# Expert blocks of a fused attention and expert layer, dispatched in two phases

### Which function is being tuned?

```python
h = h + attention(layernorm(h))              # 12 heads of 64
xf = layernorm(h)
router_logits = xf @ Wr.T                    # 8 experts
topk_vals, topk_idx = top_k(router_logits, 2)
routing_weights = softmax(topk_vals)
expert_out[e] = gelu(xf @ Wi[e].T + bi[e]) @ Wo[e].T + bo[e]      # 192 -> 768 -> 192
h = h + sum_k routing_weights[k] * expert_out[topk_idx[k]]
```

### What was edited?

The blocks run in two phases. The first ten blocks are blocks that rows of batches 0 to 6 fill completely (there are always at least ten). Their table is made from the counts after batch 6 in three parts (`head_counts`, `head_experts`, `head_rows`), inside the last pairs of batch 7's attention; batch 6's masks and rank move from pair 5 to pair 4 there. Batch 7's routing is spread over the first six blocks' steps on PE, ACT and DVE; PE writes its products to `sbank[2:4]` rather than to the shared banks. The table of the other blocks (`blocks_done`, `rest_counts`, `rest_rows`) excludes those already done. Padding is written from SyncE's queue alone, behind the rows of block 7; GpSimd scatters batch 7's rows between two loads of weights. The row loads of blocks 0 and 1 wait for the first table and batches 0 to 6; from block 10 on they wait for the second table, all rows and the padding. The load of `wd` is released in pair 3 of the last batch, after the last projection, not at the start of pair 4. There are still 31 blocks.

```diff
+FIRST = 10
 # SyncE
             sp.wait_ge(r_blk, 1)
+            sp.wait_ge(s_scat, 16 * 2 * MT * (B - 1))
+            for u in range(2):
+                load_rows(u, u)
             sp.wait_ge(h_done, B * MT)
             sp.dma_start(out[0:NTOK, :]..., h[:]).then_inc(h_out, 16)
+            for n in range(FIRST - 2):
+                load_next(n, n % 2)
+                if n == 5:
+                    sp.wait_ge(s_rpad, 16)
+                    sp.wait_ge(r_end, 1)
+                    for e in range(E):
+                        pad_region(e)
+            sp.wait_ge(r_blk, 2)
             sp.wait_ge(s_xginit, 16)
             sp.wait_ge(s_scat, 16 * 2 * NT)
             sp.wait_ge(s_pads, 16 * E)
-            for u in range(2):
-                load_rows(u, u)
...
 # GpSimd
-            route_rstd(B - 1)
-            rows_scattered(B - 2)
-            scatter_rows(B - 1)
             pool.wait_ge(r_blk, 1)
             for u in range(2):
                 load_weights(u, u)
+            route_rstd(B - 1)
+            rows_scattered(B - 2)
+            weights_next(-1)
+            weights_next(0)
             pool.wait_ge(h_out, 16)
             scatter_results(0, 0)
+            for n in range(1, 4):
+                weights_next(n)
+                if n == 3:
+                    scatter_rows(B - 1)
+                    weights_next(4)
+                scatter_next(n, (n - 1) // 2, n % 2)
...
 # TensorE, last batch, then blocks
+                    elif p == 4:
+                        if route and not more:
+                            route_rank(b, b - 1, total=True)
...
-            for kt in range(2):
-                route_transpose(B, B - 1, kt)
-            ring.copied(B, ring.mark())
-            route_logits(B)
-            route_rank(B, B - 1, total=True)
...
+            for n in range(6):
+                hidden(n + 1, (n + 1) // 2, (n + 1) % 2)
+                block_transpose(n + 2, n // 2 + 1, n % 2)
+                if n == 1:
+                    last_logits()
+                elif n == 3:
+                    last_rank()
+                expert_rows(n, n % 2)
+                if n == 0:
+                    last_transposes()
+            with pe.Fori(3, NBLK // 2) as i:
...
 # ScalarE, blocks
+            for n in range(6):
+                block_gelu(n + 1, (n + 1) % 2)
+                if n == 3:
+                    gap_exp(B - 1)
+                block_high(n + 2, n % 2)
+                if n == 0:
+                    last_transposed()
+                    copy_rows(B - 1)
+                elif n == 1:
+                    last_logits()
...
 # VectorE, last batch, then blocks
+                    elif p == 4:
+                        if route and not more:
+                            route_masks(r)
+                            route_weights(r)
+                            route_slots(b, r, total=True)
+                            head_counts()
...
+                        if not more:
+                            head_experts()
...
             pair_copied(B, NPAIR - 1)
+            head_rows()
+            blocks_done()
...
+            route_rows(r)
+            for n in range(6):
+                hidden_low(n + 1, (n + 1) % 2)
+                block_low(n + 2, n % 2)
+                if n == 2:
+                    route_choose(B, r)
+                elif n == 3:
+                    route_weights(r)
+                    last_slots(r)
+                    step(dve.tensor_copy(ends[:], nxt[0:1, :]), r)
+                    dve.engine_nop().then_inc(r_end, 1)
+                elif n == 4:
+                    rest_counts()
+                elif n == 5:
+                    rest_rows()
+                results(n, n // 2, n % 2)
+                address_copy(n // 2 + 1, n % 2)
+                if n == 2:
+                    route_masks(r)
+            with dve.Fori(3, NBLK // 2) as i:
```

More of the change, by code:

```diff
@@ L39 @@
 NBLK_LOADED = NBLK + 1
+FIRST = 10
+assert FIRST <= (2 * (NTOK - SEQ) - E * (BR - 1)) // BR
 SLOTS = E * REGION + BR
@@ L165, in fused_layer_kernel @@
         brow = sb(ctx, "brow", [1, NBLK_LOADED], I32)
+        full = sb(ctx, "full", [P, E])
+        finc = sb(ctx, "finc", [P, E])
+        done = sb(ctx, "done", [P, E])
+        ahead = sb(ctx, "ahead", [P, E])
+        start = sb(ctx, "start", [P, E])
+        base_up = sb(ctx, "base_up", [P, E])
+        row_no = sb(ctx, "row_no", [1, NBLK_LOADED])
         bo_bc = sb(ctx, "bo_bc", [P, E * D])
@@ L377, in _, with pad_region @@
             sp.dma_start(wd[:].bitcast(F32).rearrange("p (e f) d -> p e (f d)", e=E), down_parts.rearrange("e p c -> p e c")).then_inc(s_down, 16)
[L378 to L388, removed]
+            def pad_region(e):
+                end = sp.value_load(ends[0:1, e:e + 1], min_val=0, max_val=SLOTS - BR)
+                sp.dma_start(xg[bass.ds(end, BR), :].rearrange("(p j) r -> p j r", p=P), pads[:]).then_inc(s_pads, 16)
             def load_rows(n, u):
@@ L392, in load_rows, with load_next @@
                 sp.dma_start(xr[u][:], xg[bass.ds(slot, BR), :].rearrange("(j p) r -> p j r", p=P)).then_inc(b_load[u], 16)
+            def load_next(n, u):
+                sp.wait_ge(b_x, n + 1)
+                sp.wait_ge(b_addr, n + 1)
+                load_rows(n + 2, u)
             sp.wait_ge(r_blk, 1)
+            sp.wait_ge(s_scat, 16 * 2 * MT * (B - 1))
+            for u in range(2):
+                load_rows(u, u)
+            sp.wait_ge(h_done, B * MT)
+            sp.dma_start(out[0:NTOK, :].rearrange("(t p) d -> p t d", p=P), h[:]).then_inc(h_out, 16)
+            for n in range(FIRST - 2):
[6 more added lines that the diff above has]
+            sp.wait_ge(r_blk, 2)
             sp.wait_ge(s_xginit, 16)
@@ L397, in _ @@
             sp.wait_ge(s_pads, 16 * E)
-            for u in range(2):
-                load_rows(u, u)
-            with sp.Fori(0, NBLK // 2) as i:
+            with sp.Fori(0, (NBLK_LOADED - FIRST) // 2) as i:
                 for u in range(2):
[L402 to L405, removed]
+                    load_next(FIRST - 2 + 2 * i + u, u)
             for u in range(2):
@@ L513, in scatter_results, with weights_next, scatter_next @@
                                             in_=yv[u][:, j, :], in_offset=None, compute_op=ALU.add).then_inc(b_scat[u], 16)
+            def weights_next(n):
+                pool.wait_ge(b_h, 3 * n + 6)
+                pool.nop(nofuse=True)
+                load_weights(n + 3, (n + 1) % 2 if isinstance(n, int) else 1 - u)
+            def scatter_next(n, i, u):
+                pool.wait_ge(b_scat[1 - u], 32 * i + 32)
+                pool.sem_inc(y_free[1 - u], 1)
+                scatter_results(n, u)
             pool.wait_ge(s_parts, 32 * E)
@@ L518, in _ @@
                 load_weights(u, u)
-            for u in range(2):
-                pool.wait_ge(b_h, 3 * u + 3)
-                load_weights(u + 2, u)
+            route_rstd(B - 1)
+            rows_scattered(B - 2)
+            weights_next(-1)
+            weights_next(0)
             pool.wait_ge(h_out, 16)
             scatter_results(0, 0)
-            def scatter_next(n, i, u):
-                pool.wait_ge(b_scat[1 - u], 32 * i + 32)
-                pool.sem_inc(y_free[1 - u], 1)
-                scatter_results(n, u)
-            with pool.Fori(0, NBLK // 2 - 1) as i:
+            for n in range(1, 4):
[4 more added lines that the diff above has]
+                scatter_next(n, (n - 1) // 2, n % 2)
+            scatter_next(4, 1, 0)
+            for n in range(5, FIRST - 3):
+                weights_next(n)
+                scatter_next(n, (n - 1) // 2, n % 2)
+            pool.wait_ge(r_blk, 2)
+            with pool.Fori((FIRST - 4) // 2, NBLK // 2 - 1) as i:
                 for k in range(2):
                     n, u = 2 * i + 1 + k, 1 - k
-                    pool.wait_ge(b_h, 3 * n + 6)
-                    pool.nop(nofuse=True)
-                    load_weights(n + 3, 1 - u)
+                    weights_next(n)
                     scatter_next(n, i, u)
@@ L770, in batch @@
                             route_logits(b)
+                    elif p == 4:
+                        if route and not more:
+                            route_rank(b, b - 1, total=True)
                     elif p == 5:
-                        if route:
+                        if route and more:
                             route_rank(b, b - 1)
@@ L789, in _, with last_transposes, last_logits, last_rank @@
                 output_rows(B, m)
-            for kt in range(2):
-                route_transpose(B, B - 1, kt)
-            ring.copied(B, ring.mark())
-            route_logits(B)
-            route_rank(B, B - 1, total=True)
+            def last_transposes():
+                pe.wait_ge(r_ln, B)
+                for kt in range(2):
+                    for m in range(MT):
```

(121 more changed lines are left out.)

3 lines of the change are left out of this document (1 added, 2 removed).

### What did one profiled run look like?

One profiled execution on the slowest core, in us unless ns is written; L12 is line 12 of the kernel. 1 busy time (PEld: TensorE's weight loads), 2 busy tenths in 40 slices (PEclk: granted clock), 3 DMA queues, 4 the chain that ended last, 5 costly groups with the idle time before them and its releaser, 6 DMA issues.

```text
span 914.1 us, 19132 instructions
## 1 busy us (share of the span) xinstructions
PE 794.5 (87%) x5452; PEld 655.0 (72%) x5453; DVE 606.3 (66%) x1594; ACT 513.5 (56%) x1371; POOL 357.5 (39%) x399
## 2 busy tenths in 40 slices
PE   2657999999999999999999999984099999999993
PEld 1346668767668668668678678654089999999993
DVE  0357786877877877877877876862246666666663
ACT  1324776675675675675675675751065555555561
POOL 6741321334334334334334333323325444445453
PEclk9978999999999999999999999996589999999998
DMA  5526000401401401301301302176748888888882
GB/s 148 125 67 220 3 1 14 152 2 48 151 0 54 144 0 61 138 0 67 131 0 73 125 0 89 51 311 241 254 143 220 219 219 215 219 225 220 225 218 40
DMA packets 46992, 110.52 MB, mean 121 GB/s; under 512 B 6578, under 2 KB 34067, under 8 KB 39443
## 3 DMA queue, kind: packets, MB, share of 16 engines
q0 software_dynamic: 17248, 51.38, 21.2%
q1 hardware_dynamic: 29138, 57.73, 19.4%
q10 hardware_dynamic: 576, 1.06, 0.3%
HBM read 74.27 MB, written 36.05 MB: 121 GB/s over the span
## 4 chain that ended last, share of the span: by engine, by line
PE 61%; DVE 14%; issue 8%; ACT 8%; POOL 5%; DMA 2%; DVEq 0%; POOLq 0%; SPq 0%; ACTq 0%
PE bank L818 12%; PE bank L668 8%; PE sbank L831 7%; PE sbank L648 7%; PE bank L636 6%; PE bank L676 5%; ACT pr L927 5%; PE bank L627 4%; PE bank L659 4%; POOL g L430 4%; PE sbank L832 3%; DVE pr L1275 3%; DVE nmax L1261 3%; DVE kT L1174 2%; PE bank L806 2%
## 5 line engine op out<-in xcount | busy, mean ns | idle before, releaser
L480 POOL TENSOR_SCALAR pr<-pr,rinv 128x384 f32<-128x384 f32 x96 | 124.5, 1307 | 304.1 <-DVE rinv L1265 290.8
L927 ACT ACTIVATE pr<-sbank,nmax 128x384 f32<-128x384 f32 x288 | 165.1, 585 | 68.9 <-DVE nmax L1261 68.6
L1261 DVE TENSOR_REDUCE nmax<-sbank 128x2 f32<-128x768 f32 x144 | 133.3, 953 | 17.8 <-PE sbank L648 12.7
L512 POOL DMA_INDIRECT out<-yv,dst x62 | 98.7, 1591 | 114.5 <-DVE yv L1466 97.5
L659 PE MATMUL bank<-ident,pr 128*128 128x128 f32 x864 | 112.5, 276 | 18.4 <-DVE kT L1174 17.6
L1038 ACT ACTIVATE hg<-bank,bi_t 128x256 f32<-128x256 f32 x186 | 77.8, 473 | 88.4 <-PE bank L818 88.4
L659 PEld LDWEIGHTS bank<-ident,pr 128*128 128x128 f32 x864 | 96.2, 141 | 31.9 <-DVE kT L1174 28.5
L818 PE MATMUL bank<-xT,wu 128*128 128x256 f32 x930 | 116.4, 283 | 0.5 <-DVE xT L1440 0.3
L818 PEld LDWEIGHTS bank<-xT,wu 128*128 128x128 f32 x930 | 110.6, 191 | 5.3 <-issue 3.7
L636 PE MATMUL bank<-xb,wq 128*128 128x384 f32 x480 | 111.5, 364 | 1.8 <-DVE xb L1158 1.5
L1450 DVE TENSOR_TENSOR hT<-hg,hT 128x512 fp32r<-128x512 f32 x93 | 61.6, 690 | 77.2 <-ACT hT L1043 77.2
(11 more groups left out here) (167 smaller groups left out, 1146.8 us busy)
## 6 DMA issues: line engine op xcount, KB each, us to landing
wu<-up_parts POOLq DMA_DIRECT2D x32, 1152.0 KB, 6.7
up_parts<-up SPq DMA_DIRECT2D x8, 1152.0 KB, 4.2
down_parts<-down SPq DMA_DIRECT2D x8, 1152.0 KB, 6.5
wd<-down_parts SPq DMA_DIRECT2D x1, 9216.0 KB, 26.8
xr<-routed_rows SPq DMA_DIRECT2D x32, 258.0 KB, 3.1
down<-in_WoT SPq DMA_DIRECT2D x8, 576.0 KB, 5.9
up<-in_WiT SPq DMA_DIRECT2D x8, 384.0 KB, 3.4
raw_last<-in_WiT SPq DMA_DIRECT2D x16, 192.0 KB, 4.0
```

Of the source, the lines that this page charges most:

```text
L480: pool.tensor_scalar(pr[p % 2][:, hd, 0, :], pr[p % 2][:, hd, 0, :], rinv[:, p % 2, 0, hd:hd + 1], None, ALU.mult).then_inc(p_norm, 1)
L927: act.activation(pr[p % 2][:, hd, m, :], sbank[:, half + hd, 0:SEQ], ACT.Exp, bias=nmax[:, p % 2, m, hd:hd + 1], accum_out=rsum[:, p % 2, ...
L1261: dve.tensor_reduce(nmax[:, p % 2, m, :], sbank[:, half:half + 2, 0:SEQ], AX_X, ALU.max, negate=True).then_inc(s_max, 1)
```

### How fast was the old version?

| what | before |
|---|---|
| time, median of 3 runs | 915.57 us (914.88 to 916.58) |
| profiled execution: its own time / its span | 915.88 us / 914.1 us |
| PE busy | 794.5 us (87%) |
| PEld busy | 655.0 us (72%) |
| DVE busy | 606.3 us (66%) |
| ACT busy | 513.5 us (56%) |
| POOL busy | 357.5 us (39%) |
| PE in the chain of waits | 61% |
| mean DMA rate over the span | 121 GB/s |

### What was predicted before the run?

Where the change acts, latency rather than an engine was taken to bound the kernel. Sum: 915.6 - 33 (earlier block 0) + 3 (batch 7's products) + 2 (attention waiting) + 4 (stalls) = about 892 us, range 884 to 902.

### What happened to the run time?

Run time went down by 1.5%.

The kernel took 901.95 us (median of 4 runs, 901.20 to 903.06) where the kernel before took 916.08 us beside it: ratio 0.985, 95% interval 0.9835 to 0.9865, so 14.1 us less. The profiled execution took 901.2 us, with a span of 899.5 us.

The account below looks back on a forecast made before the run.

Parts of the forecast that it names:

- three terms given back: Losses set against the earlier block start: 3 us routing products, 2 us attention waiting, 4 us stalls in the first ten blocks.
- the last term: First ten blocks: copy of h, padding and batch 7's scatter meet DMA engines already 0.85 busy; about 4 us of stalls.
- The gain itself: Gap between output projection and first block: block 0 starts near 629 us instead of 662.4, 33 us saved.
- Batch 7's products on TensorE: Batch 7's routing products, now inside the TensorE-bound block stage: 5.42 us at clock 0.50, about 3 us at full clock.
- Waiting in the last attention pairs: Last attention pairs: rank and table steps delay VectorE, about 2 us of waiting.
- The way to slower: First ten blocks: transfers and GpSimd's 7 us of scatters starve weight loads, 3.5 us per block, about 918 us; chance 0.04.

### Where the prediction held and where it failed

The forecast was 892 us, 24 us or 2.6% less than before, for an earlier start of the blocks less three terms given back; the time is 901.95 us, 14.1 us or 1.5% less, at the very edge of the range of 884 to 902. The direction held, and so did the mechanism of the gain. The failed step is the last term, 4 us for stalls in the first ten blocks from the added bytes: they cost about 11, chiefly because both loads of one block, its weights and its rows, came late. The gain itself was put 4.2 us too high, and 2 us were charged for a delay that costs nothing. In the profiled executions 28.8 us were gained and 14.2 given back.

**What bounds the kernel, and the gain.** The prediction said that the 39 us between the output projection and the first block were latency, and that only batch 6's scatter and a row load would remain. That is so: block 0's transposes start at 633.6 us instead of 662.4. This gain of 28.8 us is the cause of the faster time. It was put at 33, with a start at 629. Batch 6's scatter's data landed at 624.0, not 622, and the row load took 8.33 us where the prediction left about 7 for it and the way there. Batch 6's slots came only 3.8 us sooner (the scatters start at 611.84, before at 615.65), and the six issues (6.4 us to the start of the last) kept their length. With the 2.3 MB store of h held back until these rows had landed, the load took 7.13 us, within the 6.9 to 8.3 us that it took in kernels with the store in place, so the store isn't shown to be what lengthened it; what did stays open.

**Batch 7's products on TensorE, put at 3 us.** They take about 3.0 at full clock in the block stage: 0.66 us for the transposes, 1.24 for the logits and 1.06 for the rank (671.45 to 672.51 us). This term was right.

**Waiting in the last attention pairs, put at 2 us.** The output projection does end 3.1 us later (626.1 against 623.0), chiefly because TensorE waits 2.4 us for batch 6's masks on VectorE. But the first rows land at 633.4, so this delay is not in the sum at all: the prediction added a delay that lies off the path.

**Stalls in the first ten blocks, put at 4 us.** From block 0's transposes to the end of the span the kernel before takes 251.7 us and the kernel after 265.9. Of the 14.2 us more, 3.0 are batch 7's products. For 9.2 us TensorE is idle, and 2.1 us are lost at half clock: the hidden layer of block 8 took 5.7 us where the others take 3.6. Nearly all of this is one event, an idle time of 8.46 us between 690 and 710 us with the slow hidden layer behind it; another 1.5 us lies earlier, where TensorE waits for VectorE, which also routes batch 7 now (0.9 and 0.6 us).

The prediction counted bytes against idle DMA time. What happened is that both loads of block 8 came late. On GpSimd the weights stood behind six scatters of batch 7's rows and behind a wait of 8.34 us for the landing of earlier results, and went out at 700.39 us. On SyncE the rows stood behind eight padding writes, which take 9.57 us to issue: they went out at 692.64 us, where the addresses they wait for had been copied by 688.8, and with the padding in portions they went out 0.8 us behind that copy. So the padding cost them about 3 us of issue, and their landing took 5.4 us besides, where 3.0 is the median.

The waits overlap, so lifting one uncovers the other. With the weights moved ahead alone, TensorE waited 4.45 us for the rows, whose load took 9.84 us (898.73 us); with the six scatters in thirds between three blocks, it waited 7.51 us for the rows, whose load took 11.22 (901.67 us, no gain); with the padding in three portions alone, it waited 5.93 us for the weights (898.46 us). With weights ahead and padding in portions together, the 8.46 us shrank to 2.96, the time to 896.97 us, ratio 0.9802 (0.9774 to 0.9831) against 0.985 (0.9835 to 0.9865), and the stage from block 0 on to 261.3 us, where the two edits alone left it at 264.1 and 264.0. With all padding two blocks later the time was 902.89 us and the stage 269.1: the waits moved with it.

So about 4.5 of the roughly 11 us (4.6 by the stage, 4.4 by the ratios) are shown to come from the order in which the two queues issue the same bytes. The other part stays open: with both edits, 5 us more idle time than before is left in the block stage (its length less TensorE's busy time: 261.3 - 240.3 = 21.0 us, against 251.7 - 235.7 = 16.0), and some of the lower clock stays too (0.79 from 700 to 705 us). Some of the idle time is order again: the weights of block 9 went out at 704.52 us, behind two waits of 4.86 and 4.32 us for landings on GpSimd's queue, though the hidden layer that used their buffer had ended at 695.9, and TensorE waited 1.64 us for them. That the added bytes cause the rest is likely, since the row loads of 9.84 and 11.22 us, were in flight with full DMA engines (DMA shares of 1.07 and 1.11 from 690 to 700 us, against 0.76 with the change alone), but no run took the bytes away.

The Trainium skill, "DMA: Bandwidth & Descriptors", section "Issuing engines are not separate DMA queues", says that transfers issued from different engines share the same 16 DMA engines and interleave, and that spreading them saves only the issue time. The traces agree with both halves: GpSimd's load of block 7's weights, issued amid SyncE's padding and behind batch 7's scatters, took 8.1 us, where 6.7 was the median of the kernel before; and issue time is part of what the change paid by moving all padding to SyncE, 9.57 us for eight writes where the kernel before split them over two queues in under 5 us each (4.85 and 4.57 us in its timeline). The section calls this time usually small beside the transfer. For one write that is so here, about 1.2 us against a median of 6.8 us to landing, but eight in a row took longer than one landing, and the rows behind them paid about 3 us.

**The way to slower.** The prediction feared that scatters and transfers would starve the weight loads of all ten blocks by 3.5 us each. Loads did come late, but only around blocks 7 and 8: from 720 us to the tail TensorE is busy for 160.09 of 160.30 us.

### What carries over to other kernels?

When work is moved from a gap into a busy stage, list for each queue what now stands ahead of the next load the stage needs; a wait for a landing ahead of such a load belongs on the list (here 8.34 us of the lateness of block 8's weights). If two loads are late for the same step, the later one hides most of the other's wait: here 5.35 us for weights showed beside 1.24 for rows, and lifting the first uncovered 4.45 of the second. So look for the second wait before judging an edit. Padding in portions between the loads, with the weights ahead, brought about 4.5 us here; moved later in one piece it brought nothing.

### What did the runs show of the hardware?

A wait of 5.35 us was charged twice. TensorE had run at full clock (1.00 from 690 to 700 us, in the busy times of the stretches); behind the wait its granted clock was at the lower level, 1.2 instead of 2.4 GHz, for the first part of the block, so that 30 matmuls took 5.7 us instead of 3.6, with 0.79 and 0.87 as the mean clock from 700 to 710 and from 710 to 720 us. A wait of 1.46 us a few microseconds earlier had left the next 30 matmuls at 3.79 us. The clock fell behind shorter waits too: with weights ahead and padding in portions TensorE was idle for 1.39, 1.01 and 0.57 us between 690 and 698.2 us, and the mean clock from 700 to 705 us was 0.79. The Trainium skill, "TensorE: Matmul & The Clock Gate", section "What's actually happening", says that the clock falls to half when the engine has been idle and comes back with activity; the trace agrees, with these numbers.
